# Selective scan of a vision tower: the three products of a state in one instruction and its three scans in one run

### What does this kernel compute?

```python
dt = softplus(dtx @ dt_w.T + dt_b)
A = -exp(A_log)
dA = exp(dt[..., None] * A)
dBu = dt[..., None] * Bm[:, :, None, :] * u[..., None]

def step(h, inp):
    dA_t, dBu_t, C_t = inp
    h = dA_t * h + dBu_t
    y = einsum('bdn,bn->bd', h, C_t)
    return (h, y)

_, ys = scan(step, h0, (dA, dBu, C))
y = ys + u * D
y = y * silu(z)
return y @ out_w.T
```

### Which lines change?

The four PSUM banks of the products become one tile; the row of B for even states lies in its last bank and for odd states in its first, and one instruction over 3x512 elements writes the three products into the three banks beside or onto it, over the chunks in reverse for even states so that the bank with B is overwritten last. One scan instruction over 1536 columns then takes the three chunks in a run; as dA is zero at the first token of each image, nothing crosses between chunks. The instruction that multiplies waits for the whole scan of the state before, and the scan for the whole product and for TensorE's additions of all three tiles of the state two before. The counters of H and of the products now rise by three at once. The ring of dA becomes six tiles and that of C two, and some buffers change places. GpSimd, TensorE and ScalarE keep their instructions of 512 columns.

```diff
--- before.py
+++ after.py
@@ -2274,24 +2274,26 @@
         diag = m.sb("diag", [P, DC, 5, P])
         xc = m.sb("xc", [P, DC, SB, SEQ + 3])
         us = m.sb("u", [P, 2, DC, BLK])
-        rest = m.sb("rest", [3 * BC + RANK, BLK])
-
-        rows32 = R.top[0:BC, 4 * BLK:5 * BLK]
+
+        rows32 = R.top[0:BC, 6 * BLK:7 * BLK]
         parts = m.sb("parts", [3 * BC, 2, BLK], BF16)
         mid = m.sb("mid", [3 * BC, BLK], BF16)
         dtr = slice(3 * BC, 3 * BC + RANK)
         dts = m.sb("dt", [P, 2, DC, BLK])
         du = m.sb("du", [P, DC, BLK])
-        ln = R.top[:, 5 * BLK:5 * BLK + DC * BLK].rearrange("p (c n) -> p c n", c=DC)
+        ln = m.sb("ln", [P, DC, BLK])
         RD = 6
-        RA = 4
-        RC = 4
+        RA = 6
+        RC = 2
         dA = R.top[:, 0:RA * BLK].rearrange("p (a n) -> p a n", a=RA)
+        rest = R.top[0:3 * BC + RANK, 7 * BLK:8 * BLK]
         H = m.sb("H", [P, RD, BLK])
         Cs = m.sb("Cs", [P, RC, BLK])
         Cd = nc.dram_tensor("ms_C", [2, NS, BLK], F32).ap()
-        bc = [m.ps(f"w{k}", [P, 512]) for k in range(2)]
-        xx = [m.ps(f"x{k}", [P, 512]) for k in range(2)]
+
+        four = m.ps("wx", [P, 4, 512])
+        bc = [four[:, 0], four[:, 3]]
+        xx = [four[:, 1], four[:, 2]]
         py = [m.ps(f"y{k}", [P, 512]) for k in range(DC)]
         early = m.ps("early", [P, 512])
         NBLK = DIRS * NB
@@ -2322,13 +2324,23 @@
 
             return ap[:, :, j * BLK:(j + 1) * BLK] if isinstance(j, int) else ap[:, :, bass.ds(j * BLK, BLK)]
 
-        def term(n, c):
-
-            return xx[c][:] if c < 2 else bc[n % 2][:]
-
-        with phase(nc, "ms", "c", "A", "dg", "full", "free", "u", "zs", "pj", "r1", "bcp", "cd", "c0", "c1", "c2", "c3",
+        def term(n):
+
+            return four[:, 1:4] if n % 2 else four[:, 0:3]
+
+        def last_over_rows(ap, n):
+
+            return ap if n % 2 else ap[:, ::-1]
+
+        def state_of(ring, n):
+            return run(ring[:, n % 2 * DC:n % 2 * DC + DC])
+
+        def run(ap):
+            return ap.rearrange("p c n -> p (c n)")
+
+        with phase(nc, "ms", "c", "A", "dg", "full", "free", "u", "zs", "pj", "r1", "bcp", "cd", "c0", "c1",
                    "sp", "ln", "dt", "bc", "bu", "ea", "hh", "hc", "yy", "out", "v", also=(weights.loaded,)) as (block, s):
-            sc = (s.c0, s.c1, s.c2, s.c3)
+            sc = (s.c0, s.c1)
 
             @block.sync
             def _(sp):
@@ -2557,17 +2569,16 @@
 
                 def state(j, b, n):
                     dve.wait_ge(s.bc, j * NS + (n + 1))
-                    for c in range(DC):
-
-                        dve.wait_ge(s.hh, j * ST + ((n - 1) * DC + c + 1 + RD))
-                        nc.vector.tensor_tensor(term(n, c), bc[n % 2][:], du[:, c], ALU.mult).then_inc(s.bu, 1)
-                    for c in range(DC):
-                        q = n * DC + c
-                        dve.wait_ge(s.yy, j * ST + (q + 1))
-                        dve.wait_ge(s.bu, j * ST + (q + 1) + 1)
-                        dve.wait_ge(s.ea, j * ST + (q + 1) + 1)
-                        nc.vector.tensor_tensor_scan(H[:, q % RD], dA[:, q % RA], term(n, c), 0.0,
-                                                     ALU.mult, ALU.add).then_inc(s.hh, 1)
+
+                    dve.wait_ge(s.hh, j * ST + (n * DC + RD))
+                    nc.vector.tensor_tensor(last_over_rows(term(n), n), bc[n % 2].unsqueeze(1).broadcast_to([P, DC, BLK]),
+                                            last_over_rows(du[:], n), ALU.mult).then_inc(s.bu, DC)
+                    dve.wait_ge(s.yy, j * ST + (n * DC + DC))
+                    dve.wait_ge(s.bu, j * ST + (n * DC + DC) + 1)
+                    dve.wait_ge(s.ea, j * ST + (n * DC + DC) + 1)
+
+                    nc.vector.tensor_tensor_scan(state_of(H, n), state_of(dA, n), run(term(n)), 0.0,
+                                                 ALU.mult, ALU.add).then_inc(s.hh, DC)
 
                 def finish(j, b):
```

### What does the profiler show before the change?

How to read it: one execution, slowest core, us unless ns; L and a number is a source line. 1 busy time by engine, 2 the same in 40 slices (tenths; PEclk the granted TensorE clock), 3 DMA queues, 4 the chain that set the end, 5 groups by cost and what they waited for, 6 DMA issues and landing times. The chain is left out here.

```text
span 3124.4 us, 63571 instructions
## 1 busy us (share of the span) xinstructions
PE 2582.2 (83%) x24406; PEld 1799.2 (58%) x24406; DVE 1749.3 (56%) x3336; ACT 1067.8 (34%) x1779; POOL 1213.7 (39%) x1004
## 2 busy tenths in 40 slices
PE   4776599798779599977899989778898888966598
PEld 4456599733665489945799967323333333323597
DVE  5453300183824722217777731359999999997222
ACT  2333144300622011122333332256665566632122
POOL 3012155370213023303566610036666666663154
PEclk9997699898989599988999998888999999998699
DMA  5100366600001146510000030111111111110365
GB/s 132 34 7 2 100 165 162 158 1 11 3 14 47 40 124 153 124 36 8 3 5 4 5 97 1 29 38 41 45 48 44 45 44 43 46 44 0 103 158 128
DMA packets 87584, 179.08 MB, mean 57 GB/s; under 512 B 15446, under 2 KB 51338, under 8 KB 83850
## 3 DMA queue, kind: packets, MB, share of 16 engines
q1 hardware_dynamic: 65850, 153.84, 18.0%
q0 software_dynamic: 21504, 22.03, 3.8%
HBM read 154.06 MB, written 23.35 MB: 57 GB/s over the span
## 5 line engine op out<-in xcount | busy, mean ns | idle before, releaser
L2359 POOL TENSOR_TENSOR ms_H<-ms_H,ms_Cs 128x512 f32<-128x512 f32 x384 | 487.5, 1298 | 312.8 <-DVE ms_H L2569 312.8
L2436 PE MATMUL ms_y<-ms_H,ident 128*128 128x512 f32 x768 | 416.6, 659 | 121.8 <-POOL ms_H L2359 69.7
L2436 PEld LDWEIGHTS ms_y<-ms_H,ident 128*128 128x128 f32 x768 | 141.8, 203 | 379.3 <-POOL ms_H L2359 279.0
L2504 ACT ACTIVATE xnT<-ms_dt,m3x_A 128x504 f32<-128x504 f32 x384 | 267.0, 712 | 201.1 <-DVE ms_H L2569 197.0
L2569 DVE TENSOR_TENSOR_SCAN ms_H<-xnT,ms_x 128x512 f32<-128x512 f32 x256 | 296.9, 1200 | 6.4 <-ACT xnT L2504 6.1
L1206 POOL TENSOR_TENSOR nw_T<-nw_N,nw_i 128x384 f32<-128x384 f32 x192 | 188.4, 1013 | 101.3 <-DVE nw_N L1320 94.8
L2563 DVE TENSOR_TENSOR ms_x<-ms_w,ms_du 128x512 f32<-128x512 f32 x256 | 163.8, 685 | 17.2 <-PE ms_w L2398 14.3
L1463 PE MATMUL f1e_u<-f1e_xT,f1e_wu 96*128 96x256 f32 x768 | 171.0, 383 | 0.9 <-ACT f1e_xT L1489 0.9
L1463 PEld LDWEIGHTS f1e_u<-f1e_xT,f1e_wu 96*128 96x128 f32 x768 | 147.2, 192 | 21.1 <-issue 1.3
L1279 ACT ACTIVATE nw_Q<-nw_p 128x384 f32<-128x384 f32 x192 | 94.2, 491 | 187.2 <-PE nw_p L1225 187.2
L2569 DVE TENSOR_TENSOR_SCAN ms_H<-xnT,ms_w 128x512 f32<-128x512 f32 x128 | 152.6, 1192 | 0.0
(11 more groups left out here) (516 smaller groups left out, 4922.6 us busy)
## 6 DMA issues: line engine op xcount, KB each, us to landing
ms_Cs<-ms_C SPq DMA_DIRECT2D x128, 256.0 KB, 3.3
f1e_wu<-in_f_up SPq DMA_DIRECT2D x16, 1152.0 KB, 7.7
f0e_wu<-in_f_up SPq DMA_DIRECT2D x24, 576.0 KB
f0e_wd<-in_f_down SPq DMA_DIRECT2D x24, 576.0 KB
f3e_wu<-in_f_up SPq DMA_DIRECT2D x16, 768.0 KB, 5.5
f1e_wd<-in_f_down SPq DMA_DIRECT2D x16, 576.0 KB, 8.7
tok_xt<-in_x SPq DMA_DIRECT2D x16, 480.0 KB, 4.2
f3e_wd<-in_f_down SPq DMA_DIRECT2D x16, 384.0 KB, 6.0
```

Source lines behind the costliest of these rows:

```text
L2359: nc.gpsimd.tensor_tensor(H[:, q % RD], H[:, q % RD], Cs[:, n % RC], ALU.mult).then_inc(s.hc, 1)
L2436: nc.tensor.matmul(py[c][:], R.ident[:], H[:, (n * DC + c) % RD], start=(n == 0), stop=(n == NS - 1)).then_inc(s.yy, 1)
L2504: nc.scalar.activation(seqs(dA[:, q % RA])[:, :, 1:], seqs(dts[:, b, c])[:, :, 1:], ACT.Exp, scale=A[:, c, n:n + 1]).then_inc(s.ea, 1)
```

### What were the times without the change?

| what | before |
|---|---|
| median of three runs | 3124.51 us |
| profiled execution, its time and its span | 3126.46 us, 3124.4 us |
| scan instructions (L2569) | 2070.2 us to about 2820 us of the span |
| busy from 2250 to 2400 us, of 150 us: DVE, PE, POOL, ACT | 144.82, 128.30, 96.16, 82.71 us |
| one product L2563 (128x512), mean | 685 ns |
| one scan L2569 (128x512), mean | 1200 ns |
| one multiplication by C, L2359 on POOL, mean | 1298 ns |
| L2563 idle for L2398 on PE, 2164 to 2726 us | 12.3 us, 17 times, longest 1.0 us |
| L2569 idle for L2504 on ACT, same stretch | 5.3 us, 6 times |

### What was predicted before the run?

VectorE was taken to bound the scan stage (144.82 of 150 us). Per block, 1.3 lateness, 2 convolution, 0.5 VectorE's sum and 0.5 clock and boundaries, less 0.9, gave 3 to 3.5 us, eight blocks 24: 3148 us, range 3128 to 3174.

### Faster or slower?

New time over old: 1.0208, so slower.

The kernel became slower: 3190.38 us median of four runs (3187.59 to 3195.55) against 3127.48 us for the kernel before (four runs), a ratio of 1.0208 (95% interval 1.0192 to 1.0223). The forecast was 3148 us with a range up to 3174 us, so the side was right and the size was not.

What follows compares the result with a forecast made beforehand.

Steps and rivals of the forecast that it cites:

- the side: Whole kernel: slower, given 0.72; within 0.3% 0.19, faster by over 0.3% 0.09.
- VectorE gains nothing from fewer instructions: Scan stage: the four starts removed per state are nearly free today, so VectorE itself gains nothing.
- VectorE's sum of 5.16 us per state: Each state: wide product 1.75 us, wide scan 3.33, about 0.04 for each hand-off; 5.16 against 5.13 before.
- 0.1 us of lateness on each plain state: Plain states: B ready 5.2 to 5.3 us after the scan, costing about 0.1 us each, 1.3 us a block.
- The three convolution states are paid in full, 2 us a block: Convolution states: TensorE needs 6.23 us; without the lead of about 2.5 us all three are paid, 2 us a block more.
- 0.9 us back from the longer ring of dA: Each block: the longer ring of dA gives 0.9 us back.
- 0.5 us for the clock and the boundaries of a block: Each block: 0.5 us added for the clock and boundaries.
- The last block: Counted like the others: a block grows by 3 to 3.5 us, and eight by 24.
- the mechanism: Scan stage: GpSimd starts after all 1536 columns, so TensorE's last additions come about 1 us later, then B for VectorE's product.

Runs made afterwards that it cites:

- the late starts alone: Against the kernel with only rings and buffers changed: GpSimd, ScalarE and VectorE's wait for TensorE's additions wait for whole states; 3165.81 us, ratio 1.014.

### Why the prediction had the side and missed the size

The change cost 63 us, 2.1%. The main cause is that the wide instructions replaced tile-by-tile signals by whole-state ones; the instructions themselves are not slow (1.77 and 3.35 us, against 1.89 and 3.44 us for three short ones in a row). A kernel with six short instructions per state and all the waits of the changed kernel took 3191.3 us against 3123.9 us before (ratio 1.0217), while the changed kernel took 3190.4 us (ratio 1.0208). With GpSimd alone made to wait for all three scans of a state, the kernel took 3175.5 us against 3126.8 us (ratio 1.015); with only VectorE's own waits made whole (for the scans of the state before, for the products and for the factors dA), 3157.1 us against 3123.9 us (ratio 1.0108).

- **VectorE gains nothing from fewer instructions: right.** The prediction said that the starts were nearly free because neighbours overlap. Under the same waits, four starts fewer per state brought 0.1 us in plain states (5.31 against 5.41 us) and nothing that can be measured in the whole kernel (ratios 1.0208 and 1.0217).
- **VectorE's sum of 5.16 us per state: mis-sized.** It took 1.75 and 3.33 us for the two wide instructions and 0.04 us for each hand-off between them. The instructions took 1.77 and 3.35 us. That a duration splits into a part for the columns and a part for the end, no row of the kernel before shows; from 512 to 1536 columns the product grew from 0.685 to 1.766 us and the scan from 1.200 to 3.354 us, which gives 0.54 and 1.08 us for 512 columns and 0.14 and 0.12 us beside them, as it had assumed. The hand-offs took 0.08 to 0.18 us between the wide instructions, though 0.03 and 0.04 us between short ones that waited in the same way, and a state took 5.31 us at best. That term was 0.03 us above the 5.13 us of before and is 0.18 us; over 128 states that would be 23 us instead of 4, if nothing else set the pace.
- **0.1 us of lateness on each plain state: too small.** With the late starts alone, and VectorE's short instructions overlapping as before, the plain states 2 to 6 took 5.35 us instead of 5.13. The changed kernel, with both causes, has 5.36 us there. The two do not add up, which fits a loop in which the slower of two paths sets the pace.
- **The three convolution states are paid in full, 2 us a block: right.** TensorE's queue holds a convolution in these and needs 6.23 us for each, before and after. Their sum grew from 16.74 to 18.58 us.
- **0.9 us back from the longer ring of dA: wrong in sign.** With the rings alone changed, the kernel took 3122.3 us against 3123.9 us and the scans waited 6.1 us for dA as before. In the changed kernel the wide scan needs all three factors where the first short one needed one, and in state 10, where ScalarE first loads another activation table, it waits 2.14 us: that state grew from 6.13 to 7.38 us. With a wide product but scans that wait for one factor each, it took 6.17 us.
- **The split of B and C in state 11: missing from the sum.** The split (four short instructions on VectorE for the next block) stands behind the scan. GpSimd used to be more than half through its three multiplications when the split began, and done before its last two instructions; now it starts just as the split does, and both become slower. State 11 grew from 8.26 to 9.97 us, and to 9.95 us with GpSimd's start alone made late.
- **0.5 us for the clock and the boundaries of a block: mis-sized.** State 13 alone grew from 5.13 to 6.84 us, and the boundaries gave 0.9 us back. In state 13 TensorE had stood idle and ran partly at the lower clock in the kernel before too (granted clock 0.62 over the additions, and 0.55 after); there its lead over VectorE covered the slow additions, and now no lead is left.
- **The last block: mis-sized.** It was given the same 3 us as the others and grew by 8.6 us. There TensorE has no work for a next block, stands idle in most states until GpSimd delivers, and runs at the lower clock in parts, so that products wait up to 2.0 us for the row of B. With the late starts alone it grew by 2.6 us, with VectorE's waits alone by 4.5 us, with both by 7.1 us.

The terms of the forecast add up to 3.4 us a block, which is 27 us in eight blocks, where it took 24. The first seven blocks grew by 7.0 us each: 1.8 for the convolution where 2 was forecast, 1.4 for plain states where 1.8 was, and 0.8 for the clock and the boundaries (1.7 less 0.9) where 0.5 was. The difference lies in state 10 (1.25 us more where 0.9 less was forecast) and in state 11 (1.7 us that the forecast left out). The last block adds another 5 us to the miss. So the mechanism, late signals on a path that returns to VectorE, was right; the steps that failed are the gain from the ring of dA, the split that was left out, and the last block.

Timeline of the kernel before, two parts of the split and GpSimd beside them:

```profile
2321.92 3.71 POOL L2359 TENSOR_TENSOR ms_H<-ms_H,ms_Cs 128x512 f32<-128x512 f32 x3 [1.40 <-DVE ms_H L2569]
...
2325.95 0.42 DVE L2540 CAST ms_mid<-ms_rest 32x512 bf16<-32x512 f32 x1
...
2326.40 0.68 DVE L2542 TENSOR_TENSOR ms_parts<-ms_rest,ms_mid 32x512 bf16<-32x512 f32 x1
```

And of the kernel after:

```profile
2345.61 4.09 POOL L2371 TENSOR_TENSOR ms_H<-ms_H,ms_Cs 128x512 f32<-128x512 f32 x3 [1.51 <-DVE ms_H L2580]
...
2347.19 1.38 DVE L2552 CAST ms_mid<-xnT 32x512 bf16<-32x512 f32 x1
...
2348.60 1.65 DVE L2554 TENSOR_TENSOR ms_parts<-xnT,ms_mid 32x512 bf16<-32x512 f32 x1
```

And of two kernels with short instructions and the new place of the split's buffer, first with every wait tile by tile, then with the late starts:

```profile
2323.93 0.42 DVE L2542 CAST ms_mid<-xnT 32x512 bf16<-32x512 f32 x1
2324.38 0.68 DVE L2544 TENSOR_TENSOR ms_parts<-xnT,ms_mid 32x512 bf16<-32x512 f32 x1
...
2338.22 1.38 DVE L2542 CAST ms_mid<-xnT 32x512 bf16<-32x512 f32 x1
2339.64 1.64 DVE L2544 TENSOR_TENSOR ms_parts<-xnT,ms_mid 32x512 bf16<-32x512 f32 x1
```

Before, GpSimd ended at 2325.63 us and the two took 0.42 and 0.68 us. After, GpSimd ran until 2349.70 us and they took 1.38 and 1.65 us, and GpSimd's three took 4.09 us instead of 3.71. That is 1.9 us more in the two, less 0.2 in the cast before them. The place of the split's buffer changed too, but it is not the cause: with the new place and GpSimd on time the two took 0.42 and 0.68 us, with the new place and GpSimd late 1.38 and 1.64 us. The Trainium skill, page "SBUF — State Buffer", section "Who interferes with whom", says that a VectorE instruction with two SBUF inputs contends with a GpSimd instruction that reads SBUF, and that casts can too; the trace agrees with 0.68 against 1.65 us.

Timeline of the kernel after, state 13:

```profile
2355.64 3.72 POOL L2371 TENSOR_TENSOR ms_H<-ms_H,ms_Cs 128x512 f32<-128x512 f32 x3 [5.94 <-DVE ms_H L2580]
...
2356.97 5.14 PE L2448 MATMUL ms_y<-ms_H,ident 128*128 128x512 f32 x6 [4.82 <-POOL ms_H L2371]
...
2361.95 0.38 PE L2410 MATMUL ms_wx<-ms_parts,m3x_sel 96*128 96x512 bf16 x1
...
2362.53 1.77 DVE L2574 TENSOR_TENSOR ms_wx<-ms_wx,ms_du 128x1536 f32<-128x1536 f32 x1 [1.73 <-PE ms_wx L2410]
```

The same additions in the kernel before, and then in the kernel with the wide product, short scans and GpSimd on time:

```profile
2331.74 4.51 PE L2436 MATMUL ms_y<-ms_H,ident 128*128 128x512 f32 x6 [3.66 <-POOL ms_H L2359]
...
2337.99 5.49 PE L2448 MATMUL ms_y<-ms_H,ident 128*128 128x512 f32 x6 [3.62 <-POOL ms_H L2371]
2338.83 1.77 DVE L2574 TENSOR_TENSOR ms_wx<-ms_wx,ms_du 128x1536 f32<-128x1536 f32 x1
...
2344.27 1.77 DVE L2574 TENSOR_TENSOR ms_wx<-ms_wx,ms_du 128x1536 f32<-128x1536 f32 x1
```

Windows over these additions in the kernel after, the kernel before and the kernel with the wide product (window in us, its length, busy us and instructions of PE, PEld, DVE, ACT and POOL, then the granted clock, the DMA share and GB/s):

```profile
2356.97:2362.11 5.14, 5.14 (x7) 1.95 (x7) 3.74 (x2) 0.48 (x1) 3.63 (x4) 0.55 0.19 49
...
2331.74:2336.25 4.51, 4.51 (x7) 1.75 (x7) 4.51 (x6) 3.54 (x6) 3.19 (x3) 0.62 0.15 44
...
2337.99:2343.48 5.49, 5.49 (x7) 1.95 (x7) 5.26 (x5) 1.09 (x2) 3.86 (x4) 0.50 0.14 48
```

In the kernel after, TensorE stood idle 4.82 us before these additions, the granted clock over them was 0.55 (mostly the lower of its two levels, 1.2 GHz), and they took 5.14 us where 3.46 to 3.6 us is usual in plain states. The row of B came late and the product waited 1.73 us. The low clock alone does not explain this. Before the change TensorE stood idle 3.66 us at this place, the clock was 0.62, the additions took 4.51 us, and the state still took 5.13 us. With the wide product and GpSimd on time it was 3.62 us, 0.50 and 5.49 us, and the state took 5.44 us (2338.83 to 2344.27), as every plain state of that kernel. What is new is GpSimd's late start, which leaves no lead to cover slow additions. Nor is the longer split needed for it: in the last block, which has no split, the additions of this state ran at a granted clock of 0.67 and took 4.68 us, and the state took 6.47 us. Where GpSimd alone was late, these additions in the last block ran at the full granted clock and took 3.58 us, and the state took 5.15 us. So it takes both, a late start and slow additions. Late and slow additions come together in several states of the last block, here in the worst:

```profile
2812.96 5.49 PE L2448 MATMUL ms_y<-ms_H,ident 128*128 128x512 f32 x6 [2.38 <-POOL ms_H L2371]
...
2818.24 0.63 PE L2410 MATMUL ms_wx<-ms_parts,m3x_sel 96*128 96x512 bf16 x1
...
2818.97 1.77 DVE L2574 TENSOR_TENSOR ms_wx<-ms_wx,ms_du 128x1536 f32<-128x1536 f32 x1 [1.96 <-PE ms_wx L2410]
```

How much of the 1.7 us in state 13 and of the 8.6 us in the last block belongs to the clock alone was not separated.

### What carries over to other kernels?

Before fusing short instructions on a saturated engine, read the start-to-start time of neighbours and not their durations: here 0.59 us and 1.12 us against 0.69 and 1.20 us, so that fusing had almost nothing to save. Then count what the fused instruction makes whole: it starts when its last input is ready and tells others when its last output is done, here about 2.2 us later for GpSimd's first tile. Walk the queues behind it for every special state (a table change, a block's extra work, a stretch with little matmul work), since 4.7 of the 7.0 us lost per block were in three such states. A stretch that runs slowly at no cost, because a lead covers it, is paid once the lead is gone.

### What did the runs show of the hardware?

- On VectorE, waiting for the instruction just before is not free even with the same instructions. With short instructions that waited for each other at the two boundaries of a state, 5.41 us a state; where each waited for the one three places back, which had ended, 5.13 us. The Trainium skill, page "VectorE: DVE Perf Modes", section "Rules for kernel authors", advises for chained operations to minimise their count and not the semaphores. Here the measurement decides otherwise: under the same waits, two operations fewer brought nothing (5.43 us a state with the wide product against 5.41) and four fewer 0.1 us (5.31), while the waits alone cost 0.28 us.
- One product of 1536 columns from PSUM took 1.766 us and three of 512 took 1.87 us from the first start to the last end; one scan of 1536 took 3.354 us and three took 3.43 to 3.44 us. Gaps between dependent neighbours were 0.03 and 0.04 us with short instructions and 0.08 to 0.18 us with wide ones.
- TensorE's additions took longer although their work did not change: 768 instructions had a mean of 659 ns before and 697 ns after. Those that ran wholly at the full granted clock had a median of 592 ns in both kernels, and those wholly at half of it 1061 ns; 76 of the 768 ran partly or wholly below the full clock before, and 137 after.
